# Masked attention with one joint query and key matrix: the weights multiplied on chip, rows projected once, transposed rows as keys

## The chip, the cores and the metric

The kernel runs on one core of a Trainium2 chip. The metric is device time in microseconds (us) of one execution, median of several. The core has five engines with queues of their own: TensorE (PE; its weight loads are listed apart as PEld), VectorE (DVE), ScalarE (ACT), GpSimd (POOL) and SyncE (SP), which here issues the DMA transfers. They meet only at semaphores. All data are float32.

## The reference

Four graph layers run one after the other on 2048 rows of 512 features, each on the layer-normed, clipped rows of the one before, each added to its input. The change is in the second, masked attention. `W_q`, `W_k`, `W_v` are 512x512, `adj_tensor` is 2048x2048.

```python
h = jnp.maximum(_layernorm(x, axis=-1), 0.0)
q = h @ W_q.T + b_q
k = h @ W_k.T + b_k
v = h @ W_v.T + b_v
z = (1.0 / math.sqrt(512)) * (q @ k.T)
spare_z = z * adj_tensor
spare_z = jnp.where(spare_z == 0.0, -10000.0, spare_z)
out = relu(jax.nn.softmax(spare_z, axis=1) @ v)
x = x + out
```

Since `z` is multiplied by the adjacency before the softmax, a term that is the same for a whole row of `z` does not cancel.

## The kernel before, in words

The program is a line of phases with a barrier of all engines between them: `graph_phase` (first layer), `project_phase` and `attention_phase` (the second), a relation phase that is skipped for this input's lack of entries equal to one, then `heads_phase` and `gat_mlp_phase`. In each phase every engine has its own instruction list, written by hand in program order; nothing schedules it. Buffers are named after the phase: `p_` is the projection, `t_` the attention, `g_` the first layer, `h_` and `e_` the last.

`project_phase` (lines 901 to 1050) works in G = 4 groups of 512 rows (T = 4 row tiles of 128). SP loads the first layer's output rows (`rows`), the residual (`x_rows`) and at the start gamma, beta, the biases and the three weight matrices (lines 932 to 946). DVE, per group, normalizes the rows (`layer_norm_batch`, lines 51 to 59, which asks ACT for a square root and waits), multiplies by gamma and adds beta (lines 972, 973), adds the residual (975), normalizes again into `h`, and tells PE (`h_ready`). Behind that, in `values(g - 1)` (line 964), it moves the value products of the group before out of PSUM. PE, per group, transposes `h` into `psT` (1031), ACT copies it into `HT` (997), and PE multiplies: 16 products with `wq`, 16 with `wk` into four banks `psM` (1041), then 16 with `wv` into two banks `psV` (1049). One product here is a `matmul` call with 128 output partitions, 128 contracted and 512 columns; the trace shows each such float32 call as two MATMUL records. ACT moves the results with their biases into `qT` and `kT` (1005). Its square roots (line 65) stand at fixed places in its list: the first of a group behind the four moves into `qT`, the second behind the four into `kT`. PE may start the third value product of a group only when DVE has emptied the first one's bank (`v_emptied`).

`attention_phase` takes 16 row tiles. PE multiplies a tile of `qT` by all of `kT` (line 1202, 16 products), DVE scales and masks the scores in one instruction (1121) and finds the row maximum (1124, 1125), ACT takes the exponential (1171), PE transposes it (1191), ACT copies (1166), and PE multiplies by `V` (1217) while the next tile's scores are worked on.

Of the kernel before, what the change touches and what calls it, by code (L numbers as in the profile page):

```python
# [10 lines left out]
ALU = mybir.AluOpType  # L11
# [3 lines left out]
P = 128  # L15
# [52 lines left out]
def build(nc, io, out):  # L68
# [12 lines left out]
    with ExitStack() as whole:  # L81
# [5 lines left out]
        with ExitStack() as scope:  # L87
            sb = lambda n, s, d=F32: scope.enter_context(nc.sbuf_tensor(n, s, d))
            qT, kT, V = sb("qT", [P, KT, N]), sb("kT", [P, KT, N]), sb("V", [P, NT, D])

            project_phase(nc, io, used_sems, qT, kT, V, ident, y_dram, x1_dram, tiled)
            attention_phase(nc, io, qT, kT, V, edge, has_ones, ident, x1_dram, x2_dram, l2_dram, tiled)
# [808 lines left out]
def project_phase(nc, io, used_sems, qT, kT, V, ident, y_dram, x1_dram, tiled):  # L901
# [3 lines left out]
    G = NT // T  # L905
    with ExitStack() as scope:
# [13 lines left out]
        y_free, x1_ready, h_ready = sem("y_free"), sem("x1_ready"), sem("h_ready")  # L920
# [6 lines left out]
        def _(sp):  # L927
            for g in range(G):
# [27 lines left out]
        def _(dve):  # L956
# [9 lines left out]
            for g in range(G):  # L966
# [3 lines left out]
                if g == 0:  # L970
                    dve.wait_ge(bias_in, 80)
# [10 lines left out]
                dve.sem_inc(h_ready, 1)  # L982
                if g:
                    values(g - 1)
            values(G - 1)

        @block.scalar
        def _(act):
            n = 0
# [969 lines left out]
```

## Time and profile before

| | us |
|---|---|
| median of 3 runs | 2852.89 (2850.36 to 2853.78) |
| the profiled execution | 2855.54 |
| its span, first to last instruction | 2853.8 |
| PE busy | 2542.8 (89%) |
| DVE busy | 2114.7 (74%) |
| ACT busy | 1533.2 (54%) |

A time in the trace counts from the start of the span. "Idle before" is the time an engine sat without work before a group of instructions, followed by what ended it. The granted clock (PEclk) is a share of TensorE's full 2.4 GHz: 1.00 or 0.50 in any moment, in between where a stretch has some of both. In a timeline a matmul's end is modelled, so the distance from one start to the next tells more than the duration.

### The profile page before, as it was taken

What the parts mean: (1) busy time and instruction counts of PE and PEld (TensorE: products, weight loads), DVE (VectorE), ACT (ScalarE), POOL (GpSimd) and SP (SyncE); (2) the same over time, 40 slices, a digit from 0 to 9 for tenths busy, and PEclk for the clock granted to TensorE, in tenths of its full rate; (3) what the DMA queues carried; (4) which work ended last, traced back from release to release, by engine and by line L of the source; (5) the groups of instructions that cost most, each with busy time, mean ns of one, the idle gap of its engine ahead of it and who ended that gap; (6) DMA issues with size and microseconds to landing.
All of it is one profiled execution on the core that took longest, in us unless ns stands there. A gap on an engine that the chain in (4) does not pass through costs nothing. (4 is left out here: it accounts for less than half of the span.)

```text
span 2853.8 us, 22947 instructions
## 1 busy us (share of the span) xinstructions
PE 2542.8 (89%) x7928; PEld 1114.6 (39%) x7928; DVE 2114.7 (74%) x2320; ACT 1533.2 (54%) x2462; POOL 440.2 (15%) x276
## 2 busy tenths in 40 slices
PE   5699899889997999999977599999999947899999
PEld 2244344444443444444433244444444423222224
DVE  4699999999948999999999443233433447889883
ACT  2999999999319999995995111111211212311212
POOL 0142132244102322331651000000000000000000
PEclk9899999999999999999988799999999978999999
DMA  3433211110002332122100411131332351011202
GB/s 127 170 111 115 60 40 35 39 34 30 28 27 84 98 110 87 58 66 82 47 30 15 143 47 57 44 103 59 107 108 81 118 200 63 27 46 45 82 9 81
DMA packets 145514, 207.91 MB, mean 73 GB/s; under 512 B 13961, under 2 KB 88585, under 8 KB 139881
## 3 DMA queue, kind: packets, MB, share of 16 engines
q1 hardware_dynamic: 145392, 206.38, 22.3%
q8 instruction: 66, 1.08, 0.2%
q14 instruction: 56, 0.45, 0.1%
HBM read 160.00 MB, written 46.33 MB: 72 GB/s over the span
## 5 line engine op out<-in xcount | busy, mean ns | idle before, releaser
L586 DVE SCALAR_TENSOR_TENSOR g_junk<-g_prob,g_next_trial 128x2048 uint8<-128x2048 f32 x462 | 1095.7, 2372 | 15.5
L693 ACT ACTIVATE g_junk_act<-g_prob,g_neg_trial 128x2048 uint8<-128x2048 f32 x175 | 350.4, 2002 | 3.2
L689 ACT ACTIVATE g_junk_act<-g_prob,g_neg_trial 128x2048 uint8<-128x2048 f32 x175 | 350.2, 2001 | 2.3
L528 POOL TENSOR_SCALAR g_met_trial<-g_next_trial 128x4 f32<-128x4 f32 (+1 forms) x126 | 172.6, 1370 | 1035.0 <-DVE g_next_trial L592 702.5
L1821 DVE SCALAR_TENSOR_TENSOR e_prob<-e_source,reach,edge 128x2048 f32<-128x2048 f32 (+1 forms) x160 | 298.6, 1920 | 42.3 <-PE e_acc L1852 14.4
L874 PE MATMUL g_psum<-g_B,g_late_room 128*128 128x512 f32 x512 | 242.1, 621 | 31.2 <-ACT g_late_room L631 22.6
L1852 PE MATMUL e_acc<-e_prob,Wh 128*64 128x512 f32 x1024 | 231.6, 602 | 18.3 <-ACT Wh L1741 17.3
L874 PE MATMUL g_psum<-g_X,g_late_room 128*128 128x512 f32 x512 | 238.0, 612 | 8.5 <-ACT g_late_room L631 6.2
L529 POOL TENSOR_SCALAR g_next_trial<-g_next_trial 128x4 f32<-128x4 f32 (+1 forms) x126 | 236.1, 1874 | 9.0
L1217 PE MATMUL t_psO<-V,t_PT 128*128 128x512 f32 x512 | 229.3, 595 | 4.7 <-ACT t_PT L1166 4.7
L1202 PE MATMUL t_psL<-kT,qT 128*128 128x512 f32 x512 | 224.2, 596 | 3.4 <-DVE t_score L1121 2.4
L851 PE MATMUL g_psum<-g_X,g_adj_T 128*128 128x512 f32 x512 | 225.7, 599 | 0.0
L851 PE MATMUL g_psum<-g_B,g_adj_T 128*128 128x512 f32 x512 | 222.3, 592 | 0.0
L1166 ACT COPY t_PT<-t_psT 128x512 f32<-128x512 f32 x64 | 35.9, 588 | 308.5 <-PE t_psT L1191 308.5
L1121 DVE SCALAR_TENSOR_TENSOR t_score<-t_psL,t_adj_rows 128x2048 f32<-128x2048 f32 x16 | 36.7, 2292 | 205.5 <-PE t_psL L1202 195.6
L874 PEld LDWEIGHTS g_psum<-g_B,g_late_room 128*128 128x128 f32 x512 | 98.6, 199 | 149.1 <-issue 110.1
L557 DVE TENSOR_REDUCE g_neg_max<-g_psum 128x1 f32<-128x2048 f32 x32 | 73.1, 2291 | 104.1 <-PE g_psum L820 103.5
L851 PEld LDWEIGHTS g_psum<-g_X,g_adj_T 128*128 128x128 f32 x512 | 99.0, 193 | 125.8 <-issue 125.8
L1202 PEld LDWEIGHTS t_psL<-kT,qT 128*128 128x128 f32 x512 | 97.7, 191 | 127.7 <-issue 124.5
L851 PEld LDWEIGHTS g_psum<-g_B,g_adj_T 128*128 128x128 f32 x512 | 97.3, 190 | 122.5 <-issue 122.0
L874 PEld LDWEIGHTS g_psum<-g_X,g_late_room 128*128 128x128 f32 x512 | 96.8, 196 | 122.4 <-issue 112.5
L1852 PEld LDWEIGHTS e_acc<-e_prob,Wh 128*64 128x64 f32 x1024 | 70.8, 138 | 177.1 <-issue 158.5
(196 smaller groups left out, 3132.3 us busy)
## 6 DMA issues: line engine op xcount, KB each, us to landing
g_adj_T<-in_adj_t_dram SPq DMA_DIRECT2D x256, 128.0 KB, 2.3
g_late_room<-in_adj_dram SPq DMA_DIRECT2D x16, 1024.0 KB, 5.1
t_adj_rows<-in_adj_dram SPq DMA_DIRECT2D x16, 1024.0 KB, 7.9
t_adj_T<-in_adj_t_dram SPq DMA_DIRECT2D x16, 1024.0 KB, 5.9
y<-g_late_room SPq DMA_DIRECT2D x32, 256.0 KB, 3.0
g_row_in<-y SPq DMA_DIRECT2D x32, 256.0 KB, 2.9
e_source<-src SPq DMA_DIRECT2D x8, 1024.0 KB, 6.7
g_B<-in_x_dram SPq DMA_DIRECT2D x4, 1024.0 KB, 8.9
```

The costliest lines, as they stand in the source:

```text
L528: nc.gpsimd.tensor_scalar(met_trial[:, k % 2, 0:w], next_trial[:, k % 2, 0:w], hi, None, ALU.mult).then_inc(choices_set, 1)
L529: nc.gpsimd.tensor_scalar(next_trial[:, (k + 1) % 2, 0:w], next_trial[:, k % 2, 0:w], lo, None, ALU.mult)\
L557: nc.vector.tensor_reduce(neg_max[:, n:n + 1], L(i), AX.X, ALU.max, negate=True).then_inc(max_done, 1)
L586: chain(nc.vector.scalar_tensor_tensor(out=junk[:, :], in0=row, scalar=at[:, m:m + 1], in1=row, op0=ALU.is_ge, op1=ALU.mult, accum_out=mas ...
L689: chain(nc.scalar.activation(junk_act[:, :], row, ACT.Sign, bias=neg_trial[:, :], accum_out=balance[:, :]))
L693: chain(nc.scalar.activation(junk_act[:, :], row, ACT.Relu, bias=neg_trial[:, :], accum_out=excess[:, :]))
L851: mm = nc.tensor.matmul(bank, adj_T[:, m % RING, jj, :], rows[:, j, :], start=False, stop=(j == NT - 1))
L874: mm = nc.tensor.matmul(bank, PT[:, m % 2, jj * P:(jj + 1) * P], rows[:, j, :], start=(j == 0), stop=(j == NT - 1))
L1202: mm = nc.tensor.matmul(psL[:, c * 512:(c + 1) * 512], qT[:, k, i * P:(i + 1) * P], kT[:, k, c * 512:(c + 1) * 512], start=(k == 0), stop= ...
L1217: mm = nc.tensor.matmul(psO[:, :], PT[:, nPT % 4, n * P:(n + 1) * P], V[:, m, :], start=(m == 0), stop=(m == NT - 1))
L1821: nc.vector.scalar_tensor_tensor(out=tile_of(q, j, e), in0=source[:, p % 2, e, lo:hi], scalar=reach[:, j, h:h + 1], in1=edge[:, j, lo:hi], ...
L1852: mm = nc.tensor.matmul(acc[use % RING][e * HID:(e + 1) * HID, :], Wh[:, 2 * p + e, j, :], tile_of(q, j, e)[:, c * C:(c + 1) * C], start=( ...
```

## The change

Written out, `q @ k.T` is `h (Wq^T Wk) h^T` plus a term per row, a term per column and a constant. The new kernel computes `joint = Wq^T Wk` once on PE, in the same phase (16 products), further a row `key_row` for the per-row term (4 products), and with 16 + 4 calls of a single column each `query_bias` (Wk^T bq, the per-column term, added to the new `qT`) and `both_biases` (bq.bk). ACT moves these out of PSUM (`set_up`). Per group there are then 16 products with `joint` in place of 32 with `wq` and `wk`; the transposed rows, now kept for all groups in `hT`, stand where `kT` stood. The scale goes into ACT's moves. DVE computes the per-row term with a multiply-and-sum over 512 elements for every row tile (`row_term`, a main instruction and a read of the accumulator each), between `h_ready` and `values(g - 1)`, and in the attention phase the mask instruction adds it from an operand in memory where it had multiplied by a constant. `wq` and `wk` are loaded ahead of `bv`, DVE waits only for gamma and beta ahead of its multiplication, ACT's first square root of a next group stands right behind the four copies, and the second behind the four moves into `qT`. Before, the weights came transposed from memory; now `wq` and `wk` come as they are.

```diff
-            qT, kT, V = sb("qT", [P, KT, N]), sb("kT", [P, KT, N]), sb("V", [P, NT, D])
-
-            project_phase(nc, io, used_sems, qT, kT, V, ident, y_dram, x1_dram, tiled)
-            attention_phase(nc, io, qT, kT, V, edge, has_ones, ident, x1_dram, x2_dram, l2_dram, tiled)
+            qT, hT, V, row_term = sb("qT", [P, KT, N]), sb("hT", [P, KT, N]), sb("V", [P, NT, D]), sb("row_term", [P, NT])
+
+            project_phase(nc, io, used_sems, qT, hT, V, row_term, ident, y_dram, x1_dram, tiled)
+            attention_phase(nc, io, qT, hT, V, row_term, edge, has_ones, ident, x1_dram, x2_dram, l2_dram, tiled)
...
-        wq, wk, wv = (sb(n, [P, KT, D]) for n in ("wq", "wk", "wv"))
+        wq, wk, wv, joint = (sb(n, [P, KT, D]) for n in ("wq", "wk", "wv", "joint"))
         bq, bk, bv = sb("bq", [P, KT]), sb("bk", [P, KT]), sb("bv", [P, D])
+        key_row, query_bias, both_biases = sb("key_row", [P, D]), sb("query_bias", [P, KT]), sb("both_biases", [P, 1])
...
-        HT = sb("HT", [P, KT, T * P])
+        void = sb("void", [P, D])
...
-        products = 2 * KT
+        SET_UP = KT + 2
...
-                    sp.dma_start(gamma[:], io["l0_gamma"].partition_broadcast(P)).then_inc(bias_in, 16)
-                    sp.dma_start(beta[:], io["l0_beta"].partition_broadcast(P)).then_inc(bias_in, 16)
-                    sp.dma_start(bq[:], io["l1_bq"]).then_inc(bias_in, 16)
-                    sp.dma_start(bk[:], io["l1_bk"]).then_inc(bias_in, 16)
+                    sp.dma_start(gamma[:], io["l0_gamma"].partition_broadcast(P)).then_inc(gamma_in, 16)
+                    sp.dma_start(beta[:], io["l0_beta"].partition_broadcast(P)).then_inc(gamma_in, 16)
+                    sp.dma_start(bq[:], io["l1_bq"]).then_inc(w_in, 16)
+                    sp.dma_start(bk[:], io["l1_bk"]).then_inc(w_in, 16)
+                    for t, name in ((wq, "l1_wq"), (wk, "l1_wk")):
+                        sp.dma_start(t[:], io[name].rearrange("(k p) n -> p k n", p=P)).then_inc(w_in, 16)
                     sp.dma_start(bv[:], io["l1_bv"].partition_broadcast(P)).then_inc(bias_in, 16)
-                    for t, name in ((wq, "l1_wq"), (wk, "l1_wk"), (wv, "l1_wv")):
-                        sp.dma_start(t[:], io[name].rearrange("(k p) n -> p k n", p=P)).then_inc(w_in, 16)
+                    sp.dma_start(wv[:], io["l1_wv"].rearrange("(k p) n -> p k n", p=P)).then_inc(wv_in, 16)
...
                 if g == 0:
-                    dve.wait_ge(bias_in, 80)
+                    dve.wait_ge(gamma_in, 32)
...
                 dve.sem_inc(h_ready, 1)
+                if g == 0:
+                    dve.wait_ge(bias_in, 16)
+                    dve.wait_ge(m_emptied, SET_UP)
+                for t in range(T):
+                    i = g * T + t
+                    chain(nc.vector.tensor_tensor_reduce(out=void[:, :], in0=h[:, g % 2, t, :], in1=key_row[:, :], scale=1.0, scalar=0.0,
+                                                         op0=ALU.mult, op1=ALU.add, accum_out=row_term[:, i:i + 1]))
+                dve.sem_inc(terms_done, 1)
                 if g:
                     values(g - 1)
             values(G - 1)
+            chain(nc.vector.tensor_scalar(row_term[:, :], row_term[:, :], both_biases[:, :], None, ALU.add))
...
             def move(g):
-                nonlocal n
+                part = slice(g * 512, (g + 1) * 512)
                 for k in range(KT):
                     act.wait_ge(t_filled, g * KT + k + 1)
-                    if g and k == 0:
-                        act.wait_ge(v_filled, g * T)
-                    nc.scalar.copy(HT[:, k, :], psT[k % 2][:, :]).then_inc(t_emptied, 1)
-                if g == 0:
-                    act.wait_ge(bias_in, 80)
-                for dst, bias in ((qT, bq), (kT, bk)):
-                    if g + 1 < G and dst is kT:
-                        layer_norm_sqrt(nc, act, rstd, sqrt_asked, sqrt_done, 2 * g + 2)
-                    for m in range(KT):
-                        act.wait_ge(m_filled, n + 1)
-                        nc.scalar.activation(dst[:, m, g * 512:(g + 1) * 512], psM[n % 4][:, :], ACT.Identity,
-                                             bias=bias[:, m:m + 1]).then_inc(m_emptied, 1)
-                        n += 1
+                    nc.scalar.copy(hT[:, k, part], psT[k % 2][:, :]).then_inc(t_emptied, 1)
+                if g + 1 < G:
+                    layer_norm_sqrt(nc, act, rstd, sqrt_asked, sqrt_done, 2 * g + 2)
+                for m in range(KT):
+                    n = SET_UP + g * KT + m
+                    act.wait_ge(m_filled, n + 1)
+                    nc.scalar.activation(qT[:, m, part], psM[n % 4][:, :], ACT.Identity, scale=scale,
+                                         bias=query_bias[:, m:m + 1]).then_inc(m_emptied, 1)
                 if g + 1 < G:
                     layer_norm_sqrt(nc, act, rstd, sqrt_asked, sqrt_done, 2 * g + 3)
 
+            def set_up(first, last):
+                for n in range(first, last):
+                    act.wait_ge(m_filled, n + 1)
+                    ps = psM[n % 4]
+                    if n == KT + 1:
+                        nc.scalar.activation(query_bias[:, :], ps[:, 0:KT], ACT.Copy, scale=scale)
+                        nc.scalar.activation(both_biases[:, :], ps[:, KT:KT + 1], ACT.Copy, scale=scale).then_inc(m_emptied, 1)
+                    elif n == KT:
+                        nc.scalar.activation(key_row[:, :], ps[:, :], ACT.Copy, scale=scale).then_inc(m_emptied, 1)
+                    else:
+                        nc.scalar.copy(joint[:, n, :], ps[:, :]).then_inc(m_emptied, 1)
+
             layer_norm_sqrt(nc, act, rstd, sqrt_asked, sqrt_done, 0)
+            set_up(0, 3)
             layer_norm_sqrt(nc, act, rstd, sqrt_asked, sqrt_done, 1)
+            set_up(3, SET_UP)
+            act.wait_ge(m_emptied, SET_UP)
             for g in range(G):
...
+            pe.wait_ge(w_in, 64)
+            for m in range(KT):
+                for k in range(KT):
+                    mm = nc.tensor.matmul(psM[m % 4][:, :], wq[:, k, m * P:(m + 1) * P], wk[:, k, :], start=(k == 0), stop=(k == KT - 1))
+                mm.then_inc(m_filled, 1)
+            pe.wait_ge(m_emptied, 1)
+            for k in range(KT):
+                mm = nc.tensor.matmul(psM[KT % 4][:, :], bk[:, k:k + 1].broadcast_to([P, P]), wq[:, k, :], start=(k == 0), stop=(k == KT - 1))
+            mm.then_inc(m_filled, 1)
+            pe.wait_ge(m_emptied, 2)
+            for m in range(KT):
+                for k in range(KT):
+                    nc.tensor.matmul(psM[(KT + 1) % 4][:, m:m + 1], wk[:, k, m * P:(m + 1) * P], bq[:, k:k + 1],
+                                     start=(k == 0), stop=(k == KT - 1))
+            for k in range(KT):
+                mm = nc.tensor.matmul(psM[(KT + 1) % 4][:, KT:KT + 1], bq[:, k:k + 1].broadcast_to([P, P]), bk[:, k:k + 1],
+                                      start=(k == 0), stop=(k == KT - 1))
+            mm.then_inc(m_filled, 1)
             for g in range(G):
+                part = slice(g * 512, (g + 1) * 512)
                 pe.wait_ge(h_ready, g + 1)
                 for k in range(KT):
                     if g * KT + k >= 2:
...
                     tr.then_inc(t_filled, 1)
                 pe.wait_ge(t_emptied, (g + 1) * KT)
                 if g == 0:
-                    pe.wait_ge(w_in, 48)
-                    pe.wait_ge(bias_in, 80)
-                for weight in (wq, wk):
-                    for m in range(KT):
-                        ps = bank()
-                        for k in range(KT):
-                            mm = nc.tensor.matmul(ps[:, :], weight[:, k, m * P:(m + 1) * P], HT[:, k, :], start=(k == 0), stop=(k == KT - 1))
-                        mm.then_inc(m_filled, 1)
-                        n += 1
+                    pe.wait_ge(m_emptied, SET_UP)
+                for m in range(KT):
+                    n = SET_UP + g * KT + m
+                    pe.wait_ge(m_emptied, n - 3)
+                    for k in range(KT):
+                        mm = nc.tensor.matmul(psM[n % 4][:, :], joint[:, k, m * P:(m + 1) * P], hT[:, k, part], start=(k == 0), stop=(k == KT - 1))
+                    mm.then_inc(m_filled, 1)
+                if g == 0:
+                    pe.wait_ge(wv_in, 16)
                 for t in range(T):
                     i = g * T + t
                     if i >= 2:
                         pe.wait_ge(v_emptied, i - 1)
                     for k in range(KT):
-                        mm = nc.tensor.matmul(psV[i % 2][:, :], HT[:, k, t * P:(t + 1) * P], wv[:, k, :], start=(k == 0), stop=(k == KT - 1))
+                        mm = nc.tensor.matmul(psV[i % 2][:, :], hT[:, k, i * P:(i + 1) * P], wv[:, k, :], start=(k == 0), stop=(k == KT - 1))
                     mm.then_inc(v_filled, 1)
...
-                    nc.vector.scalar_tensor_tensor(out=s_i, in0=psL[:, :], scalar=scale, in1=adj_rows[:, i % 2, :],
-                                                   op0=ALU.mult, op1=ALU.mult).then_inc(scaled, 1)
+                    nc.vector.scalar_tensor_tensor(out=s_i, in0=psL[:, :], scalar=row_term[:, i:i + 1], in1=adj_rows[:, i % 2, :],
+                                                   op0=ALU.add, op1=ALU.mult).then_inc(scaled, 1)
...
-                                                  kT[:, k, c * 512:(c + 1) * 512], start=(k == 0), stop=(k == KT - 1))
+                                                  hT[:, k, c * 512:(c + 1) * 512], start=(k == 0), stop=(k == KT - 1))
...
-        "l1_wq": v["L1_gnn_W_q"].T, "l1_wk": v["L1_gnn_W_k"].T, "l1_wv": v["L1_gnn_W_v"].T,
+        "l1_wq": v["L1_gnn_W_q"], "l1_wk": v["L1_gnn_W_k"], "l1_wv": v["L1_gnn_W_v"].T,
```

How this stands in the engines' lists, first on PE at the start of `project_phase`. Before, the list begins with the transposes of the first group and the 16 products with `wq`; `p_psT` and `p_psM` are its PSUM banks:

```order
L1031 MATMUL p_psT<-ident,p_h 128x128 [waits p_h_ready]
L1031 MATMUL p_psT<-ident,p_h 128x128 x7
L1031 MATMUL p_psT<-ident,p_h 128x128 [waits p_t_emptied]
L1031 MATMUL p_psT<-ident,p_h 128x128 x3
...
L1041 MATMUL p_psM<-p_HT,p_wq 128x512 [waits p_bias_in,p_w_in,p_t_emptied]
L1041 MATMUL p_psM<-p_HT,p_wq 128x512 x15
L1041 MATMUL p_psM<-p_HT,p_wk 128x512 [waits p_m_emptied]
```

Now the same place:

```order
L1044 MATMUL p_psM<-p_wk,p_wq 128x512 [waits p_w_in]
L1044 MATMUL p_psM<-p_wk,p_wq 128x512 x15
L1048 MATMUL p_psM<-p_wq,p_bk 128x512 [waits p_m_emptied]
L1048 MATMUL p_psM<-p_wq,p_bk 128x512 x3
L1053 MATMUL p_psM<-p_bq,p_wk 128x1 [waits p_m_emptied]
L1053 MATMUL p_psM<-p_bq,p_wk 128x1 x15
L1056 MATMUL p_psM<-p_bk,p_bq 128x1 x4
L1066 MATMUL p_psT<-ident,p_h 128x128 [waits p_h_ready]
L1066 MATMUL p_psT<-ident,p_h 128x128 x7
```

Forty calls on the weights alone now stand ahead of the first transpose and wait for `w_in`; a group's products with `wk` are gone.

On ACT at the same place, now (before, both square roots of line 65 stood ahead of everything else in the phase):

```order
L65 ACTIVATE p_rstd<-p_rstd 128x4 [waits p_sqrt_asked]
L1029 COPY p_joint<-p_psM 128x512 [waits p_m_filled] x3
L65 ACTIVATE p_rstd<-p_rstd 128x4 [waits p_sqrt_asked]
L1029 COPY p_joint<-p_psM 128x512 [waits p_m_filled]
L1027 ACTIVATE p_key_row<-p_psM 128x512 [waits p_m_filled]
L1024 ACTIVATE p_query_bias<-p_psM 128x4 [waits p_m_filled]
L1025 ACTIVATE p_both_biases<-p_psM 128x1
L1008 COPY hT<-p_psT 128x512 [waits p_t_filled,p_m_emptied]
```

The second square root, which the first group's `h` needs, now stands behind three copies out of PSUM.

On DVE at the end of the second group's normalization, the difference of the two lists (`p_h` is the clipped, normed tile, `V` the values):

```order
 L59 TENSOR_SCALAR p_h<-p_h 128x2048 [waits p_chain]
-L964 TENSOR_TENSOR V<-p_psV,p_bv 128x512 [waits p_chain,p_v_filled]
-L964 TENSOR_TENSOR V<-p_psV,p_bv 128x512 [waits p_v_filled] x3
+L993 ISA p_void,row_term<-p_h,p_key_row 128x512 [waits p_chain]
+L993 ISA row_term 128x1
+L993 ISA p_void,row_term<-p_h,p_key_row 128x512 [waits p_chain]
+L993 ISA row_term 128x1
...
+L969 TENSOR_TENSOR V<-p_psV,p_bv 128x512 [waits p_chain,p_v_filled]
+L969 TENSOR_TENSOR V<-p_psV,p_bv 128x512 [waits p_v_filled] x3
```

Four multiply-and-sums, each with its accumulator read, now stand between `h` and the moves of the values.

## Rows read from the trace of the kernel before

**Rows 1.** Stretches of projection: us, PE, PEld, DVE, ACT, POOL busy, clock, DMA share, GB/s

```profile
1606.00:1634.36 28.36, 0.00 (x1) 0.00 (x1) 18.75 (x38) 1.70 (x3) 0.00 (x0) 0.50 0.83 272
1682.10:1726.50 44.40, 43.48 (x113) 19.93 (x112) 21.41 (x42) 7.84 (x14) 0.00 (x0) 1.00 0.21 71
```

**Rows 2.** Timeline, PE in projection: start, us, what [idle before <-releaser]

```profile
1634.36 3.76 PE L1031 MATMUL p_psT<-ident,p_h 128*128 128x128 f32 x16 [32.74 <-DVEq L982]
...
1682.12 1.04 PE L1031 MATMUL p_psT<-ident,p_h 128*128 128x128 f32 x8
...
1685.21 14.00 PE L1041 MATMUL p_psM<-p_HT,p_wq 128*128 128x512 f32 x32 [0.68 <-ACT p_HT L997]
1699.05 13.90 PE L1041 MATMUL p_psM<-p_HT,p_wk 128*128 128x512 f32 x32
1712.78 13.90 PE L1049 MATMUL p_psV<-p_wv,p_HT 128*128 128x512 f32 x32
1726.52 1.04 PE L1031 MATMUL p_psT<-ident,p_h 128*128 128x128 f32 x8
```

**Rows 3.** DMA of `wk`: its issue in the timeline, then KB and us to landing

```profile
1611.03 1.19 SPq L946 DMA_DIRECT2D p_wk<-in_l_wk_dram  x1
...
p_wk<-in_l_wk_dram SPq DMA_DIRECT2D x1, 1024.0 KB, 14.6
```

**Rows 4.** Timeline, PE and PEld: products with few columns, 2.4 and 1.2 GHz

```profile
363.83 1.05 PE L884 MATMUL g_psum<-g_late_room,g_w 128*128 128x128 f32 x8
364.72 0.60 PE L778 MATMUL g_psum<-ident,g_prob 128*128 128x128 f32 x4
...
11.02 1.78 PEld L784 LDWEIGHTS g_psum<-g_q_tile,g_junk_act 64*128 64x128 f32 x8 [11.02 <-POOL ident L44]
```

**Rows 5.** Timeline and stretches: products start at 2432.88 after a long idle time

```profile
2432.88 6.27 PE L1852 MATMUL e_acc<-e_prob,Wh 128*64 128x512 f32 x16 [17.33 <-ACT Wh L1741]
...
2438.00:2439.00 1.00, 1.00 (x6) 0.24 (x2) 1.00 (x1) 1.00 (x1) 0.00 (x0) 0.90 0.00 0
```

**Rows 6.** Timeline, ACT and DVE in the second group

```profile
1682.92 2.46 DVE L51 BATCH_NORM_STATS2 p_stats<-p_rows 128x6 f32<-128x512 f32 x4
...
1685.84 0.17 DVE L53 TENSOR_SCALAR p_rstd<-p_mv 128x4 f32<-128x4 f32 x1
1699.84 0.20 ACT L65 ACTIVATE p_rstd<-p_rstd 128x4 f32<-128x4 f32 x1
...
1712.65 0.17 DVE L53 TENSOR_SCALAR p_rstd<-p_mv 128x4 f32<-128x4 f32 x1
1713.57 0.20 ACT L65 ACTIVATE p_rstd<-p_rstd 128x4 f32<-128x4 f32 x1
...
1715.96 1.23 DVE L59 TENSOR_SCALAR p_h<-p_h 128x2048 f32<-128x2048 f32 x1
...
1726.72 0.69 DVE L964 TENSOR_TENSOR V<-p_psV,p_bv 128x512 f32<-128x512 f32 x1 [2.74 <-PE p_psV L1049]
```

**Rows 7.** Timeline, DVE: a two-input operation with accumulator on 2048 elements

```profile
1834.12 2.29 DVE L1125 CUSTOM_DVE_ANT_0 t_score<-t_score,t_void 128x2048 f32<-128x2048 f32 x1
...
1836.46 0.15 DVE L1127 TENSOR_SCALAR t_neg_max<-t_row_max 128x1 f32<-128x1 f32 x1
```

**Rows 8.** Timeline, PE: the same products after idle times of several lengths

```profile
403.17 5.37 PE L874 MATMUL g_psum<-g_X,g_late_room 128*128 128x512 f32 x8 [2.27 <-ACT g_late_room L626]
...
1155.40 3.70 PE L874 MATMUL g_psum<-g_B,g_late_room 128*128 128x512 f32 x8 [1.81 <-ACT g_late_room L631]
...
1252.53 5.98 PE L874 MATMUL g_psum<-g_B,g_late_room 128*128 128x512 f32 x8 [4.25 <-ACT g_late_room L626]
```

**Rows 9.** One line each: instructions of DVE, ns min/median/max

```profile
L1121 DVE SCALAR_TENSOR_TENSOR t_score<-t_psL,t_adj_rows x16: 2291/2292/2292, 1830.5 to 2265.5; 128x2048 f32<-128x2048 f32 x16
...
L586 DVE SCALAR_TENSOR_TENSOR g_junk<-g_prob,g_next_trial x462: 2257/2352/3460, 108.0 to 1523.7; 128x2048 uint8<-128x2048 f32 x154
```

**Rows 10.** Waits of DVE in the attention phase

```profile
DVE t_score L1121 <- PE t_psL L1202: 195.6, 15, 20.0
```

More of the change, by code:

```diff
@@ L898, in graph_phase, with project_phase @@
     return range(made[0].num, made[-1].num + 1)
-def project_phase(nc, io, used_sems, qT, kT, V, ident, y_dram, x1_dram, tiled):
+def project_phase(nc, io, used_sems, qT, hT, V, row_term, ident, y_dram, x1_dram, tiled):
     N, D = io["x"].shape
@@ L905, in project_phase @@
     G = NT // T
+    scale = 1.0 / math.sqrt(D)
     with ExitStack() as scope:
@@ L919, in project_phase @@
         w_in, bias_in, y_in, x_in, x1_out = (sem(n) for n in ("w_in", "bias_in", "y_in", "x_in", "x1_out"))
-        y_free, x1_ready, h_ready = sem("y_free"), sem("x1_ready"), sem("h_ready")
+        wv_in, gamma_in = sem("wv_in"), sem("gamma_in")
+        y_free, x1_ready, h_ready, terms_done = sem("y_free"), sem("x1_ready"), sem("h_ready"), sem("terms_done")
         sqrt_asked, sqrt_done, chain_s = sem("sqrt_asked"), sem("sqrt_done"), sem("chain")
         t_filled, t_emptied, m_filled, m_emptied = (sem(n) for n in ("t_filled", "t_emptied", "m_filled", "m_emptied"))
-        products = 2 * KT
+        SET_UP = KT + 2
         block = scope.enter_context(nc.Block())
@@ L985, in _ @@
             values(G - 1)
+            chain(nc.vector.tensor_scalar(row_term[:, :], row_term[:, :], both_biases[:, :], None, ALU.add))
         @block.scalar
         def _(act):
-            n = 0
             def move(g):
-                nonlocal n
+                part = slice(g * 512, (g + 1) * 512)
                 for k in range(KT):
                     act.wait_ge(t_filled, g * KT + k + 1)
-                    if g and k == 0:
-                        act.wait_ge(v_filled, g * T)
-                    nc.scalar.copy(HT[:, k, :], psT[k % 2][:, :]).then_inc(t_emptied, 1)
-                if g == 0:
-                    act.wait_ge(bias_in, 80)
-                for dst, bias in ((qT, bq), (kT, bk)):
-                    if g + 1 < G and dst is kT:
-                        layer_norm_sqrt(nc, act, rstd, sqrt_asked, sqrt_done, 2 * g + 2)
-                    for m in range(KT):
-                        act.wait_ge(m_filled, n + 1)
-                        nc.scalar.activation(dst[:, m, g * 512:(g + 1) * 512], psM[n % 4][:, :], ACT.Identity,
-                                             bias=bias[:, m:m + 1]).then_inc(m_emptied, 1)
-                        n += 1
+                    nc.scalar.copy(hT[:, k, part], psT[k % 2][:, :]).then_inc(t_emptied, 1)
[6 more added lines that the diff above has]
+                                         bias=query_bias[:, m:m + 1]).then_inc(m_emptied, 1)
@@ L1017, in _ @@
         def _(pe):
-            n = 0
-            def bank():
-                if n >= 4:
-                    pe.wait_ge(m_emptied, n - 3)
-                return psM[n % 4]
+            pe.wait_ge(w_in, 64)
[16 more added lines that the diff above has]
+            mm.then_inc(m_filled, 1)
             for g in range(G):
+                part = slice(g * 512, (g + 1) * 512)
                 pe.wait_ge(h_ready, g + 1)
@@ L1048, in _, with attention_phase @@
                     for k in range(KT):
-                        mm = nc.tensor.matmul(psV[i % 2][:, :], HT[:, k, t * P:(t + 1) * P], wv[:, k, :], start=(k == 0), stop=(k == KT - 1))
+                        mm = nc.tensor.matmul(psV[i % 2][:, :], hT[:, k, i * P:(i + 1) * P], wv[:, k, :], start=(k == 0), stop=(k == KT - 1))
                     mm.then_inc(v_filled, 1)
-def attention_phase(nc, io, qT, kT, V, edge, has_ones, ident, x1_dram, x2_dram, l2_dram, tiled):
+def attention_phase(nc, io, qT, hT, V, row_term, edge, has_ones, ident, x1_dram, x2_dram, l2_dram, tiled):
     N, D = io["x"].shape
@@ L1058, in attention_phase @@
     CH = N // 512
-    scale = 1.0 / math.sqrt(D)
     with ExitStack() as scope:
```

## The prediction

> **What bounds the kernel now.** I read the stretches of the projection phase first, then PE's timeline in it, then who waits for whom, then DVE's and ACT's steps in one group. The first view [rows 1] shows two states. For 28.4 us PE has nothing to do, at a granted clock of 0.50: DVE normalizes the first group while the weights come in at 272 GB/s. After that PE is busy 43.48 of 44.40 us in a group, at clock 1.00, DVE for less than half of it. So the phase is PE's from the first transpose at 1634.36 [rows 2], and what PE has to do per group is what counts. A group takes 1726.52 - 1682.12 = 44.40 us: 1685.21 - 1682.12 = 3.09 for transposes and copies, then three times 16 products, each sixteen 1712.78 - 1699.05 = 13.73, or 0.858 us a product [rows 2]. With T0 the start of the first transposes, the phase before is T0 = 1634.36, 47.76 to the second group, then 3 x 44.40, so PE's last product ends near 1815.3. The attention phase behind it is PE's too: DVE waits 195.6 us there for scores [rows 10].
>
> **Products removed.** Sixteen per group in four groups: 4 x 13.73 = 54.9 us, all on the path. A group without stalls becomes 44.40 - 13.73 = 30.67 us.
>
> **Set-up added, ahead of the first transpose.** PE starts it when `wk` is there. Before it landed at 1611.03 + 14.6 = 1625.6 [rows 3]. `bv` now comes behind it, 256 KB or 0.96 us at the rate of rows 1, so 1624.7. It holds 16 + 4 full products, 20 x 0.858 = 17.2 us. The 20 calls of one column are not in the trace. The nearest are float32 products of 128 columns: 8 records start 0.89 us ahead of the next group, and two records make a call, so 0.22 us a call at clock 1.00; at the low clock 1.78 / 8 = 0.22 a record, 0.44 a call [rows 4]. The bound below is half of 0.22, were the columns half of the cost, that above 0.44. I take 0.22, as the 128 weight columns stay: 4.4 us (2.2 to 8.8). The Trainium skill, "TensorE: Matmul & The Clock Gate", section "Wait — 56ns, not 53.3ns?", gives a floor of about 62 ns a matmul where the sequencer's code decodes it. With it the 40 records would be an estimated 2.5 us.
>
> The clock is low at the start. After 17.33 us idle, products beginning at 2432.88 got the full clock at about 2438.1 [rows 5], so 5.2 us at half rate, which loses 2.6 us. Sum: 17.2 + 4.4 + 2.6 = 24.2, and T0 moves from 1634.36 to 1648.9. So of 24.2 us some 9.7 are hidden in the idle time and 14.5 are not. Against that, the first group before paid for the low clock itself, 47.76 - 44.40 = 3.36, which is now paid in the set-up. One more loss may follow the 4.4 us of one-column calls: an idle time of 4.25 us made the next eight products take 5.98 us in place of 3.70 [rows 8]. If the clock takes these calls for idle time it costs 2.3, otherwise 0. I take 2.3, the row of nearest length.
>
> Does the first group's `h` come in time? ACT's second square root waits behind three copies, so for 12 products: 1624.7 + 12 x 0.858 + 2.6 = 1637.6, and 0.6 for the copy. From that square root to `h` are 1717.19 - 1713.57 = 3.62 us [rows 6], so `h` is ready at 1641.9, 7 us ahead of PE. This wait is covered; if the cover were gone, PE would wait for ACT instead. DVE's earlier start on gamma gains nothing for the same reason.
>
> **The row term on DVE, and the wait it makes.** The multiply-and-sum of 512 elements isn't in the trace. One of 2048 with its accumulator read takes 1836.46 - 1834.12 = 2.34 us from start to next [rows 7]. A plain move of 512 takes 0.69 [rows 6], one of 2048 elements 2.29 [rows 9], so 1536 elements are 1.60 and the new one is 2.34 - 1.60 = 0.74 (bounds 0.58, a quarter of 2.34, and 2.34). Four are 3.0 us a group. In time DVE has room, but in order they stand ahead of `values`, which empties the bank that PE's third value product needs. Behind the waiting product on PE stand the next transposes, so this reaches the path. In a group that starts at T, PE wants the third at T + 30.67 - 6.87 = T + 23.8.
>
> - Second and third group: the second square root comes behind the four moves into `qT`, at T + 17.7 (1699.84 - 1682.12, the place of the first one before) [rows 6]. DVE had asked for it at T + 16.9: the last value move ends at T + 0.8, statistics take 3.1 (1682.92 to 1686.01), and first square root to second question is 1712.82 - 1699.84 = 13.0 [rows 6]. `h` at T + 21.3, row terms to T + 24.3, first value move to T + 25.04: PE waits 1.24 us. A group is 31.9.
> - First group: DVE waits for the whole set-up, with ACT's two small moves to T0 + 0.6. Row terms to + 3.6, statistics + 6.7, second question + 19.7, `h` + 23.5, row terms + 26.4, value move + 27.2: PE waits 3.4 us. After 2.27 us of idle the next eight products lost 1.67, after 4.25 us 2.28, after 1.81 us nothing [rows 8]. So 3.4 us also costs 2.0 in clock, 1.24 us nothing. The first group is 30.67 + 3.4 + 2.0 = 36.1.
> - Last group: DVE is free, 30.7.
>
> **Attention phase.** Products are the same in number and shape, and so are the buffers' sizes. The mask instruction reads its scalar from memory: instructions of that kind take 2352 ns against 2292 [rows 9], 0.06 us each (0 to 0.06), sixteen times, but under a wait for PE of 195.6 us [rows 10]; only the first tile shows it. With the last small addition on `row_term` I count 0.2 for both. ACT's moves keep their kind, its copies too: 0.
>
> **Sum.** PE's end: 1648.9 + 2.3 + 36.1 + 2 x 31.9 + 30.7 = 1781.8, against 1815.3; less 0.2 the gain is 33.3 us. From the profiled execution's 2855.5 that gives 2822.2; the median of the runs shown is 2852.9, 2.6 lower, so in a median I expect 2819.6, say 2820.
>
> **Rivals.**
> - A, DVE becomes the bound: a multiply-and-sum takes well over 0.74, say 1.4 us, with a fixed cost that doesn't shrink with the row. The first group holds two sets of four (+5.3), the next two one each (+5.3), and their waits of 3.9 us then also cost clock (+4.0): 2834. At the upper bound of 2.34 the extra is 12.8 + 12.8 + 4.0 = 29.6, and 2850 would be no gain. For it: the place is really tight, 1.24 us short already. Against it: the 2.34 us for 2048 is 0.05 above the plain instruction, so little is fixed.
> - B, the set-up runs at the low clock throughout, or the weights land late: it loses 21.6 in place of 2.6, so 2839. For it: the transfers run at once with five others, and PE's clock is low there now. Against it: continuous products took 5.2 us to get the full clock.
> - C, the cheap side: no clock loss behind the one-column calls nor the first wait (4.3), one-column calls at half price (2.2): 2813.
> - D, slower than before: PE now stops at the value banks in three groups, and the clock stays at 1.2 GHz behind them. The projection's products are 4 x 32 x 0.858 = 110 us; each tenth of them at the low clock costs 11 us, and from 30% (33.3 / 110) the kernel is slower. With half, 2875. Against it: the losses of 1.67 and 2.28 us after idle times show that the clock came back within a few us each time [rows 8], and three such losses are 7 us. The skill's page named above has a rule that speaks for D (section "A second HAM failure mode: psum-queue depth-cycling"): PE that idles briefly between groups as it cycles through PSUM banks swings between both clocks, repeatedly. By that rule each of the three waits would lose about 2, in all 4 more than my sum, 2824; the row with 1.81 us idle and no loss speaks against it for waits of 1.24.
>
> **Chances.** Forecast (2814 to 2827) 0.62, C and below 0.12, A 0.11, B 0.10, D 0.04, no change by A's far end 0.01. What this kernel's measurement can tell from no change is about 0.2%, 5.7 us. So faster 0.95, same 0.01, slower 0.04. The range reaches from C, 2812, to 2832, just short of A at 1.4 us.
>
> **What would show it.** Sixteen joint products spaced 13.7 us from the values; the first one on the weights near 1624.7, the first transpose near 1649; groups of about 36, 32, 32 and 31 us; a wait of PE for DVE's value move of about 3.4 us once and 1.2 us twice; row-term instructions 0.74 us apart; the attention phase unchanged in length. A wrong T0 speaks for B, a wrong spacing of the row terms for A. The forecast fails if PE's granted clock is below 1.00 for longer than some 10 us after the set-up, or if any stretch outside the projection moves by more than 3 us.

## The result, and the profile after

The changed kernel takes 2819.85 us in the median of four runs (2815.95 to 2825.68), the kernel before 2853.34 on the same chip. The ratio is 0.9885, 95% interval 0.9869 to 0.9900: 1.2% faster, 33.5 us. Forecast was 2820, range 2812 to 2832. That the median hits the number is in part luck: terms of the sum were missed by + 1.3, - 4.0 and + 0.8 us, which cancel only in part, and the rest of the agreement is scatter between executions (the four runs lie 10 us apart).

The page of the kernel after (share of the span; PEclk in tenths of full speed over 40 slices):

```profile
span 2814.1 us, 22878 instructions
PE 2508.7 (89%) x7880; PEld 1102.7 (39%) x7880; DVE 2126.6 (76%) x2353; ACT 1523.3 (54%) x2453; POOL 383.9 (14%) x276
PEclk8799999999998999999997989999999978999999
```

PE is busy 34.1 us less and holds the same share; DVE is busy 11.9 us more, which is 16 x 0.69 us of multiply-and-sum, whose last 0.08 us its read overlaps, and 16 x 0.06 us of the mask instruction, 12.0 in all. The timeline of PE in the projection phase, kernel after, answers to [rows 2] (start, us, engine, line, operation, in brackets the idle time before and what ended it):

```profile
1624.75 16.64 PE L1044 MATMUL p_psM<-p_wk,p_wq 128*128 128x512 f32 x32 [22.56 <-DMA p_wk<-in_l_wk_dram]
1641.22 3.60 PE L1048 MATMUL p_psM<-p_wq,p_bk 128*128 128x512 f32 x8
1644.66 4.55 PE L1053 MATMUL p_psM<-p_bq,p_wk 128*128 128x1 f32 x32
1649.07 1.85 PE L1056 MATMUL p_psM<-p_bk,p_bq 128*128 128x1 f32 x8
1650.77 3.57 PE L1066 MATMUL p_psT<-ident,p_h 128*128 128x128 f32 x16
1655.02 14.00 PE L1075 MATMUL p_psM<-hT,p_joint 128*128 128x512 f32 x32 [0.67 <-ACT hT L1008]
1668.86 7.03 PE L1084 MATMUL p_psV<-p_wv,hT 128*128 128x512 f32 x16
1678.16 7.13 PE L1084 MATMUL p_psV<-p_wv,hT 128*128 128x512 f32 x16 [2.27 <-DVE V L969]
1685.13 1.04 PE L1066 MATMUL p_psT<-ident,p_h 128*128 128x128 f32 x8
...
1710.46 7.13 PE L1084 MATMUL p_psV<-p_wv,hT 128*128 128x512 f32 x16 [1.36 <-DVE V L969]
1717.43 1.04 PE L1066 MATMUL p_psT<-ident,p_h 128*128 128x128 f32 x8
...
1742.75 7.13 PE L1084 MATMUL p_psV<-p_wv,hT 128*128 128x512 f32 x16 [1.36 <-DVE V L969]
1749.72 1.04 PE L1066 MATMUL p_psT<-ident,p_h 128*128 128x128 f32 x8
...
1781.97 13.97 PE L1236 MATMUL t_psL<-hT,qT 128*128 128x512 f32 x32 [1.42 <-PEq L908]
```

To be seen: the set-up starts when `wk` lands and lasts 26.0 us, to 1650.77. Groups last 34.36, 32.30 and 32.29 us from first transpose to first transpose; the last has 30.66, its value products counted with 13.73 us. In the first three, PE stops once for DVE's value move. The same bank has no such wait in the kernel before.

Two executions differ everywhere a little, so the stages are measured each by itself. ACT loads a table at the start of the projection phase and again at the start of the attention phase; PE's first transposes of the last layer and, within that layer, PE's first product with `Wh` are the other two marks. From these marks, in the profiled execution of each kernel of this text:

| kernel | first layer | projection | attention | last layer to the first `Wh` product | rest |
|---|---|---|---|---|---|
| before | 1606.3 | 210.2 | 516.0 | 100.4 | 420.9 |
| after | 1606.9 | 175.0 | 514.0 | 97.9 | 420.3 |
| v_first | 1603.1 | 168.9 | 514.4 | 102.3 | 421.3 |
| rows_twice | 1606.1 | 193.0 | 515.7 | 101.0 | 421.3 |
| spread | 1604.0 | 175.4 | 514.1 | 103.2 | 421.1 |
| early | 1608.3 | 168.5 | 514.0 | 97.3 | 420.6 |
| keys_too | 1608.6 | 223.6 | 514.0 | 103.3 | 421.1 |
| best | 1605.3 | 161.0 | 514.0 | 100.5 | 420.8 |
| best_wfirst | 1605.8 | 158.1 | 514.0 | 97.1 | 420.5 |

Before against after, the span is 39.7 us shorter, but only 35.1 of that is in the projection. 2.0 in the attention, 2.5 in the last layer and 0.6 behind it lie where no instruction changed (0.6 the other way in the first layer). What they are shows below: the same wait with or without a loss of clock behind it. For that reason the experiments are read by the length of the projection phase, and the times of several runs stand beside it, with their ratio to the kernel before, measured next to them.

### The profile page after: what moved, and what is told of

The parts are those of the page before. It is cut to its first block and busy times, and to the rows that moved or that the text cites. A ratio compares the mean times of both kernels' runs of the same rounds, so it can differ in the third digit from the quotient of the medians.

```text
span 2814.1 us, 22878 instructions
## 1 busy us (share of the span) xinstructions
PE 2508.7 (89%) x7880; PEld 1102.7 (39%) x7880; DVE 2126.6 (76%) x2353; ACT 1523.3 (54%) x2453; POOL 383.9 (14%) x276
## 5 line engine op out<-in xcount | busy, mean ns | idle before, releaser
L528 POOL TENSOR_SCALAR g_met_trial<-g_next_trial 128x4 f32<-128x4 f32 (+1 forms) x126 | 116.2, 922 | 1089.7 <-DVE g_next_trial L592 756.5
L529 POOL TENSOR_SCALAR g_next_trial<-g_next_trial 128x4 f32<-128x4 f32 (+1 forms) x126 | 228.4, 1813 | 9.0
L1236 PE MATMUL t_psL<-hT,qT 128*128 128x512 f32 x512 | 222.5, 592 | 3.9 <-DVE t_score L1155 2.4
L1155 DVE SCALAR_TENSOR_TENSOR t_score<-t_psL,row_term,t_adj_rows 128x2048 f32<-128x2048 f32 x16 | 37.6, 2351 | 199.7 <-PE t_psL L1236 187.9
L1236 PEld LDWEIGHTS t_psL<-hT,qT 128*128 128x128 f32 x512 | 97.1, 190 | 127.0 <-issue 123.7
L851 PEld LDWEIGHTS g_psum<-g_X,g_adj_T 128*128 128x128 f32 x512 | 97.9, 191 | 123.8 <-issue 123.8
L1886 PEld LDWEIGHTS e_acc<-e_prob,Wh 128*64 128x64 f32 x1024 | 70.6, 138 | 177.1 <-issue 158.1
```

The lines of the kernel that those rows point to most:

```text
L528: nc.gpsimd.tensor_scalar(met_trial[:, k % 2, 0:w], next_trial[:, k % 2, 0:w], hi, None, ALU.mult).then_inc(choices_set, 1)
L529: nc.gpsimd.tensor_scalar(next_trial[:, (k + 1) % 2, 0:w], next_trial[:, k % 2, 0:w], lo, None, ALU.mult)\
L851: mm = nc.tensor.matmul(bank, adj_T[:, m % RING, jj, :], rows[:, j, :], start=False, stop=(j == NT - 1))
L1236: mm = nc.tensor.matmul(psL[:, c * 512:(c + 1) * 512], qT[:, k, i * P:(i + 1) * P], hT[:, k, c * 512:(c + 1) * 512], start=(k == 0), stop= ...
L1886: mm = nc.tensor.matmul(acc[use % RING][e * HID:(e + 1) * HID, :], Wh[:, 2 * p + e, j, :], tile_of(q, j, e)[:, c * C:(c + 1) * C], start=( ...
```

## The experiments

All start from the changed kernel.

**Does the order on DVE make PE's waits?** `values` takes a first and a last tile now, and the first two of the group before move out ahead of the row terms:

```diff
                 if g == 0:
                     dve.wait_ge(bias_in, 16)
                     dve.wait_ge(m_emptied, SET_UP)
+                else:
+                    values(g - 1, 0, 2)
                 for t in range(T):
...
                 if g:
-                    values(g - 1)
+                    values(g - 1, 2, T)
```

> DVE moves the first two value tiles of the group before ahead of the four multiply-and-sums, the other two behind them; nothing else changes. Theory (the waits of PE for DVE's value move, 2.27, 1.36 and 1.36 us in the changed kernel, come only from the row terms standing ahead of the moves): all three waits go, groups become 30.7 us (the first 32 or so), the projection phase is 5.0 us shorter, about 2815 us in a median. Rival (DVE's own chain to h sets the group, so the order doesn't matter): the waits shrink by less than half and the time stays within 2 us of the changed kernel.

Measured: 2811.28 us (2808.65 to 2813.12), ratio to before 0.9848 (0.9832 to 0.9864). Projection 168.9 us, 6.1 less than after: 0.6 of it because `wk` landed sooner in this execution (set-up 17.3 us after the phase's start, 17.8 in after), 5.6 in the three groups. Expected were 5.0, the waits alone. PE's timeline of `v_first`:

```profile
1646.44 3.79 PE L1068 MATMUL p_psT<-ident,p_h 128*128 128x128 f32 x16
1650.91 14.00 PE L1077 MATMUL p_psM<-hT,p_joint 128*128 128x512 f32 x32 [0.68 <-ACT hT L1010]
1664.74 13.90 PE L1086 MATMUL p_psV<-p_wv,hT 128*128 128x512 f32 x32
1678.48 1.04 PE L1068 MATMUL p_psT<-ident,p_h 128*128 128x128 f32 x8
...
1709.14 1.04 PE L1068 MATMUL p_psT<-ident,p_h 128*128 128x128 f32 x8
```

The value products are one row of 32 records, without a wait, and a group is 30.66 us (1709.14 - 1678.48). The rival is out: all three waits were of the order alone. The first group is still 32.04 us, for its transposes and copies take 4.47 instead of 3.09. In the changed kernel that loss lay inside the wait, as the next but one experiment shows.

**Are the row terms on the path at their full price?** Each multiply-and-sum is issued twice.

```diff
                     chain(nc.vector.tensor_tensor_reduce(out=void[:, :], in0=h[:, g % 2, t, :], in1=key_row[:, :], scale=1.0, scalar=0.0,
                                                          op0=ALU.mult, op1=ALU.add, accum_out=row_term[:, i:i + 1]))
+                    chain(nc.vector.tensor_tensor_reduce(out=void[:, :], in0=h[:, g % 2, t, :], in1=key_row[:, :], scale=1.0, scalar=0.0,
+                                                         op0=ALU.mult, op1=ALU.add, accum_out=row_term[:, i:i + 1]))
```

> Each of the sixteen multiply-and-sums is done twice, with the same result. Theory (they are on the path through the value bank, four at 0.74 us): second and third group each 2.9 us longer, the first 5.9 (it holds two sets in its chain), so 11.8 us more than the changed kernel, and up to 2 us more for each of the three waits, now 8.2, 4.3 and 4.3 us long, if TensorE's granted clock falls behind them: 2832 to 2838 us. Rival (DVE has room, 76% busy, the row terms are hidden): 0 to 2 us more.

Measured: 2840.21 us (2838.21 to 2841.57), ratio 0.9952 (0.9935 to 0.9968), 2 us above the expected 2832 to 2838. Projection 193.0 us, 17.9 more than after, where 11.8 plus up to 6 were expected. PE's timeline of `rows_twice`, the three waits:

```profile
1682.37 9.50 PE L1086 MATMUL p_psV<-p_wv,hT 128*128 128x512 f32 x16 [7.90 <-DVE V L969]
...
1719.95 9.48 PE L1086 MATMUL p_psV<-p_wv,hT 128*128 128x512 f32 x16 [4.28 <-DVE V L969]
...
1757.52 9.47 PE L1086 MATMUL p_psV<-p_wv,hT 128*128 128x512 f32 x16 [4.29 <-DVE V L969]
```

The waits grew by 5.6, 2.9 and 2.9 us, 11.5 in all. And the products behind each take 9.5 in place of 7.13: 2.4 us of clock three times. A stretch behind the first of them (us; PE, PEld, DVE, ACT, POOL busy; granted clock; DMA share; GB/s) shows the low clock:

```profile
1684.00:1686.00 2.00, 2.00 (x4) 0.73 (x3) 0.00 (x0) 0.00 (x0) 0.00 (x0) 0.50 0.00 0
```

So 12 us more of row terms, on an engine that is not the one that bounds the kernel, cost 18. The Trainium skill's page "TensorE: Matmul & The Clock Gate", section "A second HAM failure mode: psum-queue depth-cycling", says that PE which pauses shortly as it goes through its banks swings between both clocks. At waits of 4.3 us and more the trace agrees, 2.4 us each. At 1.36 us, and at the 2.27 us of the kernel after, it does not show: 7.13 us follow, the full clock.

**Do the one-column calls bring the clock down?** In the kernel after, these are the stretches of 2 us around them, in the same columns:

```profile
1644.00:1646.00 2.00, 2.00 (x15) 1.53 (x14) 0.00 (x0) 0.60 (x1) 0.00 (x0) 1.00 0.92 331
1646.00:1648.00 2.00, 2.00 (x16) 2.00 (x16) 0.00 (x0) 0.00 (x0) 0.00 (x0) 0.79 0.41 158
1648.00:1650.00 2.00, 2.00 (x11) 2.00 (x11) 0.00 (x0) 0.00 (x0) 0.00 (x0) 0.50 0.00 0
```

The clock falls from 2.4 to 1.2 GHz while PE, by its records, is without a pause. Since 1644.66 it had done only one-column calls. It falls within the same block in `v_first`, `early` and `keys_too`. The experiment puts four of them behind each tile of the joint matrix and four ahead of `key_row`, into a bank that is free at that time; the `key_row` products come last. The main edit:

```diff
                 mm.then_inc(m_filled, 1)
+                for k in range(KT):
+                    nc.tensor.matmul(psV[1][:, m:m + 1], wk[:, k, m * P:(m + 1) * P], bq[:, k:k + 1],
+                                     start=(k == 0), stop=(k == KT - 1))
```

> The one-column calls no longer stand together: four follow each block of sixteen... that is, four calls behind each of the four result tiles of the joint matrix, and four ahead of the key row, into a bank that is free then. Theory (together, 6.1 us long, they let the granted clock fall to the low level, which slowed the last of them and the first group's transposes): the clock stays full, the transposes and copies take 3.1 in place of 4.25 us and the calls 0.28 us each, 1.8 us less in all. Rival (the clock falls there for another reason, such as ACT's two small moves or a wait): same loss at the same place, 0 us.

Measured: 2820.98 us (2819.62 to 2823.85), ratio 0.9887 (0.9870 to 0.9903), not told apart from the kernel after. Projection 175.4 us, 0.4 more. PE's timeline of `spread`:

```profile
1640.78 0.95 PE L1047 MATMUL p_psV<-p_bq,p_wk 128*128 128x1 f32 x8
1641.59 1.03 PE L1050 MATMUL p_psV<-p_bk,p_bq 128*128 128x1 f32 x8
1642.48 3.68 PE L1054 MATMUL p_psM<-p_wq,p_bk 128*128 128x512 f32 x8
1646.00 1.04 PE L1063 MATMUL p_psT<-ident,p_h 128*128 128x128 f32 x8
1647.60 1.15 PE L1063 MATMUL p_psT<-ident,p_h 128*128 128x128 f32 x8 [0.56 <-ACT hT L1008]
1649.42 14.00 PE L1072 MATMUL p_psM<-hT,p_joint 128*128 128x512 f32 x32 [0.67 <-ACT hT L1008]
...
1673.89 8.83 PE L1081 MATMUL p_psV<-p_wv,hT 128*128 128x512 f32 x16 [3.61 <-DVE V L969]
```

The stretches around the end of this set-up:

```profile
1644.00:1646.00 2.00, 2.00 (x6) 0.76 (x5) 0.00 (x0) 0.00 (x0) 0.00 (x0) 1.00 0.79 305
1646.00:1648.00 2.00, 1.44 (x13) 1.20 (x11) 0.88 (x3) 1.77 (x5) 0.00 (x0) 1.00 0.00 0
```

The theory on the clock holds: it stays at 1.00, with ACT's two small moves still at the end, so the rival is out. Four calls take 0.81 us (1640.78 to 1641.59), 0.20 each, in place of 0.28 each and 0.43 for the last four; the set-up is 24.5 in place of 26.0 us; transposes and copies take 3.42 in place of 4.25, not 3.1, as ACT moves `key_row` just ahead of them (the wait of 0.56). The gain expected from it, 1.8 us, does not come. The set-up ends 1.8 us sooner after the phase's start, but the first group is 2.2 us longer, 36.56 against 34.36. Its end hangs on DVE, whose chain starts when the set-up has ended, and here 0.5 us later than before, since the row terms now wait for the late `key_row` (1.09 us after the first transpose, 0.58 in after). PE arrives sooner at the third value product, so it waits 3.61 instead of 2.27 us, and behind this longer wait the products take 8.83 instead of 7.13: 1.7 us of clock.

**Is it `wk` alone that starts the set-up?** SP issues `wq`, `wk`, `bq` and `bk` right behind the first rows; gamma and beta follow, now also ahead of `x_rows`:

```diff
+                if g == 0:
+                    for t, name in ((wq, "l1_wq"), (wk, "l1_wk")):
+                        sp.dma_start(t[:], io[name].rearrange("(k p) n -> p k n", p=P)).then_inc(w_in, 16)
+                    sp.dma_start(bq[:], io["l1_bq"]).then_inc(w_in, 16)
+                    sp.dma_start(bk[:], io["l1_bk"]).then_inc(w_in, 16)
...
                 sp.dma_start(x_rows[:], tiled(io["x"])[:, both, :]).then_inc(x_in, 16)
```

> SP issues wq, wk, bq and bk right behind the first rows, ahead of x_rows, gamma and beta. Theory (the start of the set-up is set by the landing of wk alone, and the first h, ready 8.7 us ahead of PE, has room): PE starts near 1618.5 in place of 1624.75, the first transpose moves by the same 6 us, and so does all behind it: about 2814 us in a median. Rival (gamma, beta and x_rows now come late and DVE's chain becomes the first group's bound, or DVE's waits for h push the later groups): less than 2 us gained.

Measured: 2815.93 us (2810.49 to 2820.56), ratio 0.9871 (0.9855 to 0.9888). The intervals of this run and of the kernel after overlap, so the time alone does not settle it; the phase is 168.5 us, 6.5 less. The set-up starts 11.34 us after the phase instead of 17.83 (1619.64 - 1608.30 against 1624.75 - 1606.92), which is the whole gain. The theory needs one correction: PE waits for all four loads, and here `bk`, issued last, landed 0.5 us behind `wk`. DVE pays for it, without effect on PE. In DVE's timeline of `early`, the wait for beta, 3.55 us where after has 0.20, and the end of `h`:

```profile
1622.82 2.50 DVE L978 TENSOR_TENSOR p_rows<-p_rows,p_gamma 128x512 f32<-128x512 f32 x4 [3.55 <-DMA p_beta<-in_l_beta_dram]
...
1635.84 1.23 DVE L59 TENSOR_SCALAR p_h<-p_h 128x2048 f32<-128x2048 f32 x1
1646.21 0.69 DVE L994 CUSTOM_DVE_ANT_0 p_void<-p_h,p_key_row 128x512 f32<-128x512 f32 x1 [9.14 <-ACT p_both_biases L1026]
```

`h` is ready at 1637.1, PE wants it at 1645.64.

**Is the gain that of the products?** Sixteen discarded products per group are put back between the joint ones and the values:

```diff
+                pe.wait_ge(m_emptied, SET_UP + g * KT + 1)
+                for m in range(KT):
+                    for k in range(KT):
+                        nc.tensor.matmul(psM[(SET_UP + g * KT) % 4][:, :], wk[:, k, m * P:(m + 1) * P], hT[:, k, part], start=(k == 0), stop=(k == KT - 1))
```

> The changed kernel with sixteen more products per group between the joint ones and the values, with wk as weights and the transposed rows as before; their result is discarded. It restores the number of products of the kernel before and keeps the set-up and the row terms. Theory (the gain is the removed products alone, less what the set-up leaves uncovered): the waits for the value bank go, groups 44.4 us again, the projection phase 175.0 + 54.9 - 5.6 = 224.3 us against 210.2 before, so slower than before by about 14 us, 2867. Rival (much of the gain comes from the new order of loads and square roots, or from elsewhere in the program): no slower than before, 2853 or less.

Measured: 2870.5 us (2868.25 to 2872.42), ratio 1.0049 (1.0032 to 1.0066): slower than before. Projection 223.6 us against 210.2 before, +13.5, 224.3 expected. PE's timeline of `keys_too`:

```profile
1669.98 13.90 PE L1080 MATMUL p_psM<-hT,p_wk 128*128 128x512 f32 x32
1683.71 13.90 PE L1088 MATMUL p_psV<-p_wv,hT 128*128 128x512 f32 x32
1697.45 1.04 PE L1066 MATMUL p_psT<-ident,p_h 128*128 128x128 f32 x8
...
1741.85 1.04 PE L1066 MATMUL p_psT<-ident,p_h 128*128 128x128 f32 x8
```

A group is 44.40 us again (1741.85 - 1697.45), as in [rows 1], and no wait for DVE is left. So the change is two things: 54.9 us of products less, and a set-up whose net cost is 13.5 us (the first transpose comes 15.1 us later after the phase's start, the first group is 2.0 shorter, and 0.4 are lost on the way to the attention phase); the row terms cost only where a group is short enough.

**A version that beats both.** `best` joins the three edits. `best_wfirst` has the weights ahead even of the first rows.

> Three edits together: first two value moves ahead of the row terms, one-column calls spread over the set-up, wq and wk right behind the first rows. Theory (in the changed kernel the first group's wait for DVE covered the slow transposes, so spreading alone shortened the set-up and lengthened the wait; without the wait it counts): all groups 30.7 us, set-up 24.5 us from near 11.3 us after the phase's start, the phase 160.5 us against 175.0, about 2805 us in a median. Rival (spreading gives nothing in itself, or the early weights delay h so that PE waits for it now): first group 32 us or more, phase 162 to 165, 2807 to 2810.

> As best, and wq, wk, bq and bk are issued ahead even of the first rows. Theory (h has 5 us or more of room yet): the set-up starts some 3 us earlier still and everything follows, 157.5 us for the phase, about 2802. Rival (the rows, gamma and x_rows now come so late that the first h is ready after the set-up, and PE waits for DVE): phase as best or up to 3 us longer.

Measured: `best` 2805.19 us (2803.40 to 2809.11), ratio 0.9828 (0.9811 to 0.9844); `best_wfirst` 2800.06 us (2796.21 to 2805.37), ratio 0.9810 (0.9793 to 0.9827), 1.9% faster than before, where the change itself gives 1.2%. The two intervals overlap, so that the second is better than the first rests on the phase: projections 161.0 and 158.1 us, 160.5 and 157.5 expected. PE's timeline of `best_wfirst`:

```profile
1615.01 5.53 PE L1048 MATMUL p_psM<-p_wk,p_wq 128*128 128x512 f32 x8 [13.94 <-DMA p_bk<-in_l_bk_dram]
...
1638.58 1.04 PE L1067 MATMUL p_psT<-ident,p_h 128*128 128x128 f32 x8
...
1663.39 7.13 PE L1085 MATMUL p_psV<-p_wv,hT 128*128 128x512 f32 x16 [0.53 <-DVE V L971]
1670.36 1.04 PE L1067 MATMUL p_psT<-ident,p_h 128*128 128x128 f32 x8
```

The first group is 31.78 us (31.79 in `best`), between the 30.7 of the theory and the 32 of the rival: 0.53 us of waiting for the value move are left, and a wait of 0.56 for ACT's copy. What the spreading gives is the shorter set-up, 24.1 us in `best`; the other two edits were not run together without it, and their single gains would leave an estimated 175.0 - 5.6 - 6.5 = 162.9 us against the 161.0 measured. DVE's last step of the first `h` ends at 1637.2 in `best_wfirst`, 1.4 us ahead of PE, so loading the weights sooner still could gain no more than that.

## Why the prediction was right in the whole, and where it was not

- **What bounds it, and the products removed**: held. PE sets the phase, and 54.9 us are the gain to start from; `keys_too` gives them back to within 0.7 us.
- **Start of the set-up**: 1624.7 forecast, 1624.75 measured. Counted from the phase's start it is 18.4 against 17.8 us, so the close hit is luck: the phase itself began 0.6 us later in this execution.
- **Length of the set-up**: 24.2 forecast, 26.0 measured. The miss is the term of one-column calls, 4.4 us, sized from 128-column products at 0.22. They took 6.1: sixteen at 0.28 and four at 0.43, as the clock fell among them. The warm-up term was right: the joint products took 16.5 us (1624.75 to 1641.22), 16.3 forecast. The Trainium skill's page "TensorE: Matmul & The Clock Gate", section "Wait — 56ns, not 53.3ns?", gives about 62 ns a matmul where the sequencer's code decodes it. That floor did not bind here: a record took 138 ns in the block and 101 spread.
- **Loss of clock behind the calls**: 2.3 forecast on top of everything. It came, 1.2 us on the transposes (4.25 against 3.09), but cost nothing, since the first group ends with DVE. This step of the sum was wrong in kind: it added a delay on PE to a stretch whose end another engine sets. Summed rightly, from the prediction's own terms, the first group is DVE's 27.2 plus 6.9, 34.1 us, whatever PE did before: with 2.3 us of delay on PE the wait is 1.1 us, for which [rows 8] shows no loss of clock. Measured were 34.4; the sum had 38.4.
- **First wait**: 3.4 forecast, 2.27 measured, because PE came 1.2 us later; DVE's move ended the wait 27.4 us after the first transpose, 27.2 forecast. Behind it 2.0 us of clock were forecast and none lost. The losses of [rows 8] are those of eight records, which are four products in this text's words and not eight, as the prediction calls them; the sizes stand.
- **Row terms and second and third wait**: 0.74 us forecast, 0.73 from start to start measured, by the rows below; waits 1.24 us forecast, 1.36 measured; groups 31.9 forecast, 32.3 measured.

```profile
1675.11 0.69 DVE L993 CUSTOM_DVE_ANT_0 p_void<-p_h,p_key_row 128x512 f32<-128x512 f32 x1
1675.72 0.08 DVE L993 DVE_READ_ACCUMULATOR2_ANT row_term<- 128x1 f32 x1
1675.84 0.69 DVE L993 CUSTOM_DVE_ANT_0 p_void<-p_h,p_key_row 128x512 f32<-128x512 f32 x1
```

- **Attention**: the mask instruction takes 2351 ns, 2352 forecast against 2292 before [rows 9], and doesn't show in the length of the phase beyond its first tile.

Against the sum from the start of the phase: + 1.3 for the end of the set-up, - 4.0 for the first group and the clock term before it (36.1 + 2.3 forecast, 34.4 measured), + 0.8 for the two next groups, in all 1.9 us better than forecast. So the phase gained more than the forecast 33.5 us, 35.1, and the median of the whole kernel, 33.5, agrees with 33.3 by less than its executions differ. Neither sign of failure came: the clock was low for some 3 us after the set-up, and no other stretch moved by more than 2.5 us. Of the rivals, A's price was real (`rows_twice`) but its condition, a dear multiply-and-sum, not met. B didn't happen: the full clock came near 1630. C's first condition, no loss behind the first wait, came true, its cheap one-column calls did not. D's condition wasn't met at 1.4 and 2.3 us of waiting; at 4.3 it costs 2.4 us a wait and the clock comes back, so the forecast's reason against D holds too.

## What to carry to other kernels

Where a step is taken off the bounding engine, look for what the other engines now owe it in their order: here 0.7 us instructions on an engine that is busy for 76% of the span cost 5.6 us in the phase until two moves were put ahead of them. Do the sum per stretch as the later of two engines' ends, not as one engine's with everything added. Weights multiplied once pay when the products removed take longer than what the set-up leaves uncovered, and here the cheapest way to cover more of it was the order of the loads.

## What was not expected of the hardware

The loss of clock behind a wait is not a function of the wait alone. The same instruction in the last layer, behind a wait of 3.48 to 3.55 us, took 9.83 to 10.11 us in six of the nine profiled executions and 7.13 in three. One of each, kernels before and `early`:

```profile
2381.38 9.91 PE L1592 MATMUL h_psM<-h_w,h_HT 128*128 128x512 f32 x16 [3.50 <-ACT Wh L1566]
```

```profile
2339.74 7.13 PE L1627 MATMUL h_psM<-h_w,h_HT 128*128 128x512 f32 x16 [3.54 <-ACT Wh L1601]
```

The second tile's scores in the attention phase, behind 2.38 to 2.44 us, took 15.70 us in two of them (before at 2.38, `rows_twice` at 2.44) and 14.00 in the other seven, all at 2.44. These two places alone move a run by 2.8 and 1.7 us, and they are most of the 4.6 us by which the profiled execution gained more than its projection phase. So a price such as that of [rows 8] should be taken with a chance and not as sure: the first wait after the change was 2.27 us, as in the first of those rows, and lost nothing. What decides between the two outcomes was not settled here. That the clock also falls while PE issues twenty one-column calls without a pause, and not when four or eight at a time stand between full products, is shown by the stretches of the kernel after and by `spread`.
